# Attention in steps of two batches, with each batch's mask brought by a transfer

### What is the reference?

```python
def attention(x, Wq, Wk, Wv, Wo, ..., k_blocks, v_blocks, block_tables, kv_lens):
    q, k, v = ...                      # 8 query heads, 4 key heads, 32 wide; RMS norm and rotation
    k_blocks = k_blocks.at[blk, :, off, :].set(...)      # the new keys and values are written first
    v_blocks = v_blocks.at[blk, :, off, :].set(...)
    scores = einsum('bghtd,bgsd->bghts', qg, k_all) * SCALE
    allowed = (kpos <= pos) & (kpos > pos - 128)
    p = softmax(where(allowed, scores, -inf))
    return einsum('bghts,bgsd->bghtd', p, v_all) ... @ Wo.T

x = x + einsum('bct,bcd->bdt', x, L0_weights[idx0])
x = x + attention(x, ...)
x = x + (x @ W.T + ((x @ A[i].T) @ Bm[i].T) * s[i])
x = x + einsum('bct,bcd->bdt', x, L3_weights[idx3]) + bias[idx3]
```

### Which lines change?

A step takes two batches: 19 steps a phase for 36. Scores of a pair lie side by side in the banks, and VectorE waits for both. TensorE runs two scores, two transposes (of the pair two steps back), the finishing pieces of the step and then two weighted sums (three steps back); before, the pieces came after the weighted sum. A step may hold two pieces. There are four shifted and four pT buffers for three and two, the new ones in q_area, which is free in this part. The mask comes by a transfer on POOL's queue, with a semaphore for each of eight buffers; gathers start two batches later.

```diff
-LAG = 3
-STEPS = PB + LAG + 1
+NP = PB // 2
+STEPS = NP + 3
 VTR = (8, 8)
 VP = 8
-UNIT_AT = PB // 2 + LAG + 2
-
-PIECES = {0: ("y", 0), 1: ("y", 1), 3: ("lo", 0)}
-for _q in range(4):
-    PIECES[4 + 2 * _q] = ("x3", _q)
-    PIECES[5 + 2 * _q] = ("l3", _q)
+UNIT_AT = NP // 2 + 3
+PIECES = {0: (("y", 0),), 1: (("y", 1),), 2: (("lo", 0),), 3: (("x3", 0),), 4: (("l3", 0), ("x3", 1)),
+          5: (("l3", 1), ("x3", 2)), 6: (("l3", 2), ("x3", 3)), 7: (("l3", 3),)}
...
-        shifted = [cut(352 * s, 352).rearrange("p (j k) -> p j k", j=2) for s in range(3)]
+        shifted = [t.rearrange("p (j k) -> p j k", j=2)
+                   for t in (cut(0, 352), cut(352, 352), cut(704, 352), q_area[:, 1024:1376])]
         probs = [cut(1056 + 352 * s, 352).rearrange("p (j k) -> p j k", j=2) for s in range(PR)]
         normed = [cut(2464 + 352 * s, 352).rearrange("p (j k) -> p j k", j=2) for s in range(PR)]
-        pT = [cut(3872 + 512 * s, 512) for s in range(2)]
+        pT = [cut(3872, 512), cut(4384, 512), q_area[:, 0:512], q_area[:, 512:1024]]
...
-                    sp.wait_ge(S["s_done"], ph * PB + 22)
+                    sp.wait_ge(S["s_done"], ph * PB + 25)
...
                         at = pool.value_load(mask_at[0:1, bass.ds(ph * PB + b, 1)], min_val=0, max_val=OFFS)
-                        g.tensor_tensor(masks[b % 8], mask_wide[:, bass.ds(at, KEYS)],
-                                        cols[:, 15:16].broadcast_to([P, KEYS]), op=ALU.add).then_inc(S["mask_ready"], 1)
+                        pool.dma_start(masks[b % 8], mask_wide[:, bass.ds(at, KEYS)]).then_inc(S[f"mask_in{b % 8}"], 16)
...
-                        if b == 2:
+                        if b == 4:
...
-                        for n, v0, k0 in ((0, 2, 14), (1, 8, 17)):
+                        for n, v0, k0 in ((0, 4, 16), (1, 10, 19)):
...
+                    if step < NP:
+
+                        if step % 8 == 0:
+                            pe.wait_ge(S[f"q_in{step // 8}"], 16 * (ph + 1))
+                        if step or later:
+                            pe.wait_ge(S["shifted_done"], 2 * (ph * PB + 2 * step))
+                        for i in range(2):
+                            b = 2 * step + i
+                            for g in range(G):
+                                last = mm(bank[g // 2][64 * (g % 2):64 * (g % 2) + 64, KEYS * i:KEYS * i + KEYS],
+                                          q_heads[HD * g:HD * g + HD, 64 * b:64 * b + 64], kT[HD * g:HD * g + HD, b, :],
+                                          start=True, stop=True)
+                            last.then_inc(S["s_done"], 1)
...
+                    if 0 <= step - 2 < NP:
+                        for b in (2 * (step - 2), 2 * (step - 2) + 1):
+
+                            pe.wait_ge(S["norm_done"], 2 * (ph * PB + b + 1))
+                            if later or b >= 2:
+                                pe.wait_ge(S["pt_moved"], ph * PB + b - 1)
+                            elif b == 0:
+                                pe.wait_ge(S["vtr_moved0"], 8)
+                                pe.wait_ge(S["vtr_moved1"], 8)
+                            for c in range(2):
+                                for j in range(2):
+                                    last = nc.tensor.transpose(bank[2 + b % 2][0:KC, (2 * c + j) * P:(2 * c + j + 1) * P],
+                                                               normed[b % PR][:, j, c * KC:c * KC + KC], ident[:, :])
+                            last.then_inc(S["pt_done"], 1)
                     if later and step in PIECES:
-                        finish((2 * ph - 1, 1, ph), PIECES[step], False)
+                        for piece in PIECES[step]:
+                            finish((2 * ph - 1, 1, ph), piece, False)
                     if step - UNIT_AT in PIECES:
-                        finish((2 * ph, 0, ph + 1), PIECES[step - UNIT_AT], not later)
+                        for piece in PIECES[step - UNIT_AT]:
+                            finish((2 * ph, 0, ph + 1), piece, not later)
                     if not more and step == STEPS - 2:
                         end_y(0)
-                    if more and 0 <= step - PB < 3:
-                        transpose_keys(ph + 1, step - PB, True)
+                    if 0 <= step - 3:
+                        for b in (2 * (step - 3), 2 * (step - 3) + 1):
+                            pe.wait_ge(S["pt_moved"], ph * PB + b + 1)
+                            if later and b % 16 == 0:
+                                pe.wait_ge(S[f"v_half{b // 16}"], 32 * VP * ph)
+                            if b % 4 == 0 and (later or b):
+                                for half in range(2):
+                                    pe.wait_ge(S[f"o_moved{half}"], 8 * ph + b // 4)
+                            for c in range(2):
+                                for j in range(2):
+                                    last = mm(bank[4][64 * j:64 * j + 64, (b % 4) * P:(b % 4) * P + P],
+                                              vK[0:KC, c, b * G + 2 * j:b * G + 2 * j + 2, :].rearrange("p g d -> p (g d)"),
+                                              pT[b % 4][0:KC, c * 256 + j * P:c * 256 + j * P + P], start=c == 0, stop=c == 1)
+                            last.then_inc(S["av_done"], 1)
+                    if more and 0 <= step - NP < 3:
+                        transpose_keys(ph + 1, step - NP, True)
...
+                    if step < NP:
+                        for i in range(2):
+                            b = 2 * step + i
+                            if i == 0:
+                                dve.wait_ge(S["s_done"], ph * PB + b + 2)
+                            dve.wait_ge(S[f"mask_in{b % 8}"], 16 * (ph * (PB // 8) + b // 8 + 1))
+                            if i == 0 and b >= 4:
+                                dve.wait_ge(S["exp_done"], 2 * (ph * PB + b - 2))
+                            elif i == 0 and later:
+                                dve.wait_ge(S["exp_done"], 2 * (ph * PB))
+                            hold(dve)
+                            for j in range(2):
+                                v.tensor_tensor_reduce(out=shifted[b % 4][:, j, :], in0=bank[j][:, KEYS * i:KEYS * i + KEYS],
+                                                       in1=masks[b % 8], scale=-1.0, scalar=3.0e38, op0=ALU.add, op1=ALU.min,
+                                                       accum_out=neg_max[:, 2 * b + j:2 * b + j + 1]).then_inc(S["shifted_done"], 1)
...
+                    b = 2 * (step - 4) + 1
                     if b >= 0 and b % 4 == 3:
-
                         dve.wait_ge(S["av_done"], ph * PB + b + 1)
                         if later:
                             dve.wait_ge(S["y_done"], 4 * ph - 2 + 2 * (b // 16))
                         for g in range(2):
                             last = v.tensor_copy(*own_heads(b, g))
                         last.then_inc(S["o_moved0"], 1)
-                    if later and step - 1 in PIECES:
-                        finish((2 * ph - 1, 1, ph * PB - 16, ph), PIECES[step - 1], False)
-                    if step - 1 - UNIT_AT in PIECES:
-                        finish((2 * ph, 0, ph * PB, ph + 1), PIECES[step - 1 - UNIT_AT], not later)
-                    if more and 0 <= step - PB + 1 < 3:
-                        sort_keys(ph + 1, step - PB + 1, True)
-                    if more and 0 <= step - PB < 3:
-                        move_keys(ph + 1, step - PB, True)
+                    if 0 <= step - 1 < NP:
+                        for b in (2 * (step - 1), 2 * (step - 1) + 1):
+                            dve.wait_ge(S["exp_done"], 2 * (ph * PB + b + 1))
+                            v.reciprocal(p_inv[:, 2 * b:2 * b + 2], p_sum[:, 2 * b:2 * b + 2]).then_inc(S["inv_done"], 1)
+
+                            dve.wait_ge(S["inv_done"], ph * PB + b + 1)
+                            if b >= PR:
+                                dve.wait_ge(S["pt_done"], ph * PB + b - PR + 1)
+                            elif later:
+                                dve.wait_ge(S["pt_done"], ph * PB)
+                            for j in range(2):
+                                v.tensor_scalar(normed[b % PR][:, j, :], probs[b % PR][:, j, :], p_inv[:, 2 * b + j:2 * b + j + 1], 1.0,
+                                                ALU.mult, ALU.mult).then_inc(S["norm_done"], 1)
+                    if later and step in PIECES:
+                        for piece in PIECES[step]:
+                            finish((2 * ph - 1, 1, ph * PB - 16, ph), piece, False)
+                    if step - UNIT_AT in PIECES:
+                        for piece in PIECES[step - UNIT_AT]:
+                            finish((2 * ph, 0, ph * PB, ph + 1), piece, not later)
+                    if more and 0 <= step - NP + 1 < 3:
+                        sort_keys(ph + 1, step - NP + 1, True)
+                    if more and 0 <= step - NP < 3:
```

(83 more changed lines are left out.)

### Where does the old version spend its time?

One profiled execution on the slowest core, in us unless ns is written; L12 is line 12 of the kernel. 1 busy time (PEld: TensorE's weight loads), 2 busy tenths in 40 slices (PEclk: granted clock), 3 DMA queues, 4 the chain that ended last, 5 costly groups with the idle time before them and its releaser, 6 DMA issues.

```text
span 638.2 us, 12925 instructions
## 1 busy us (share of the span) xinstructions
PE 483.0 (76%) x3649; PEld 315.5 (49%) x3649; DVE 392.7 (62%) x1427; ACT 326.5 (51%) x953; POOL 257.6 (40%) x359
## 2 busy tenths in 40 slices
PE   0032798544654769989988998986998898998897
PEld 0021697433443645544564654562565565554565
DVE  6595599987399463574555585553566555466532
ACT  0210344234133574564674795672677575677561
POOL 4048266664754136860027862037852020122000
PEclk9985799867698785588999999996999999999999
DMA  4789775779986411457343787453586452250000
GB/s 122 107 268 390 270 220 183 201 286 392 404 291 226 156 30 45 118 188 241 64 117 75 170 227 281 84 122 77 128 206 228 150 116 65 38 108 2 10 26 33
DMA packets 125634, 103.14 MB, mean 162 GB/s; under 512 B 94179, under 2 KB 112339, under 8 KB 121592
## 3 DMA queue, kind: packets, MB, share of 16 engines
q1 hardware_dynamic: 105136, 48.92, 28.5%
q0 software_dynamic: 14480, 48.52, 22.4%
q10 hardware_dynamic: 5944, 4.84, 3.3%
HBM read 88.14 MB, written 39.14 MB: 199 GB/s over the span
## 4 chain that ended last, share of the span: by engine, by line
PE 40%; DVE 16%; DMA 13%; issue 12%; ACT 10%; POOL 4%; ACTq 2%; POOLq 2%; DVEq 0%; SPq 0%
PE bank L793 7%; PE bank L754 6%; PE bank L780 5%; DMA ring<-x_T 4%; PE bank L703 4%; PE bank L717 4%; PE bank L736 2%; ACT ring L1382 2%; ACT small L1399 2%; PE bank L709 2%; ACTq L1231 2%; DVE ring L994 2%; DVE ring L984 2%; DVE ring L1132 2%; PE bank L724 2%
## 5 line engine op out<-in xcount | busy, mean ns | idle before, releaser
L1132 DVE CUSTOM_DVE_ANT_0 ring<-bank,ring 128x176 f32<-128x176 f32 x256 | 77.1, 338 | 145.8 <-PE bank L754 114.4
L1382 ACT ACTIVATE ring<-ring 128x176 f32<-128x176 f32 x256 | 110.8, 434 | 107.1 <-DVE ring L1132 105.5
L576 POOL TENSOR_TENSOR ring<-mask_wide,cols 128x176 f32<-128x176 f32 x128 | 63.7, 502 | 169.6 <-DVE ring L1132 108.2
L793 PE MATMUL bank<-ring,arena 88*64 88x128 f32 x1024 | 90.2, 300 | 12.7 <-ACT small L1399 10.4
L780 PE MATMUL bank<-ident,ring 128*88 128x128 f32 x512 | 87.6, 297 | 0.0
L754 PE MATMUL bank<-arena,qT_ph 32*64 32x176 f32 x1024 | 73.8, 357 | 15.0 <-DVE ring L1132 8.1
L1154 DVE TENSOR_SCALAR ring<-ring 128x176 f32<-128x176 f32 x256 | 75.8, 338 | 4.6
L793 PEld LDWEIGHTS bank<-ring,arena 88*64 88x64 f32 x1024 | 57.9, 144 | 40.4 <-issue 24.5
L1392 ACT ACTIVATE ring<-bank 88x512 f32<-88x512 f32 x128 | 74.1, 579 | 1.8 <-PE bank L780 1.4
L780 PEld LDWEIGHTS bank<-ident,ring 128*88 128x88 f32 x512 | 53.1, 129 | 33.8 <-issue 19.8
L754 PEld LDWEIGHTS bank<-arena,qT_ph 32*64 32x64 f32 x1024 | 28.4, 139 | 62.5 <-issue 45.1
(11 more groups left out here) (215 smaller groups left out, 783.9 us busy)
## 6 DMA issues: line engine op xcount, KB each, us to landing
v_keys<-arena SPq DMA_DIRECT2D x3, 2816.0 KB, 12.0
arena<-v_keys SPq DMA_DIRECT2D x96, 88.0 KB
block_rows<-arena POOLq DMA_DIRECT2D x3, 2048.0 KB, 9.0
arena<-block_rows POOLq DMA_DIRECT2D x3, 2048.0 KB, 12.8
x_T<-ring SPq DMA_DIRECT2D x16, 256.0 KB, 2.2
ring<-x_T SPq DMA_DIRECT2D x16, 256.0 KB, 5.6
q_T<-ring SPq DMA_DIRECT2D x16, 256.0 KB, 5.6
qT_ph<-q_T SPq DMA_DIRECT2D x8, 512.0 KB, 4.2
```

Of the source, the lines that this page charges most:

```text
L576: g.tensor_tensor(masks[b % 8], mask_wide[:, bass.ds(at, KEYS)], cols[:, 15:16].broadcast_to([P, KEYS]), op=ALU.add).then_inc(S["mask_read ...
L793: last = mm(bank[4][64 * j:64 * j + 64, (b % 4) * P:(b % 4) * P + P], vK[0:KC, c, b * G + 2 * j:b * G + 2 * j + 2, :].rearrange("p g d -> ...
L1132: v.tensor_tensor_reduce(out=shifted[b % 3][:, j, :], in0=bank[j][:, 0:KEYS], in1=masks[b % 8], scale=-1.0, scalar=3.0e38, op0=ALU.add, op ...
L1382: s_.activation(probs[b % PR][:, j, :], shifted[b % 3][:, j, :], ACT.Exp, scale=-1.0, bias=neg_max[:, 2 * b + j:2 * b + j + 1], accum_out= ...
```

### What were the times without the change?

| | |
|---|---|
| time, median of 3 | 639.33 us (637.88 to 641.48) |
| profiled execution | 639.93 us, span 638.2 us |
| mean granted TensorE clock | 0.90 |
| attention phases, first to last score matmul | 219.5 to 613.9 us |

### Did it help?

The edit cost 0.97% of the run time.

The kernel takes 645.96 us (median of nine, 641.87 to 649.4) for 639.33 before: the ratio is 1.0097, with an interval of 1.0071 to 1.0124. The profiled execution took 641.87 us, a span of 640.1 us, which is the short end of the nine.

The account below looks back on a forecast made before the run. TensorE was taken to set the pace in the attention phases, with only its idle time changing: -7.4, -4, +12.6 and about +1 sum to +2 us on 639.33, forecast 641.5 us, range 625 to 658.

Parts of the forecast that it names:

- TensorE's idle time alone, by 2 us: Attention phases: TensorE sets the pace and the change alters only its idle time on the path, summing to +2 us.
- hidden by eight buffers: Mask on POOL's queue: 0.50 us of POOL becomes a transfer, which eight buffers ahead should hide.
- late masks behind gathers: POOL's queue: masks coming late behind gathers would cost more; no size given.
- the issue, estimated at 1.02 us: POOL: issuing a mask's transfer was estimated at the gathers' 1.02 us, replacing 0.50 us of POOL.
- A stall ahead of the weighted sum in every second step without a finishing piece: TensorE idles 1.9 us per place behind the longer chain to the moved heads; about 23 us for 10.4, +12.6.
- The wait ahead of x3: TensorE's 7.4 us ahead of x3 goes, as x3 comes a whole step after the low-rank product: -7.4.
- VectorE's hold on the scores: TensorE's 8.1 us wait ahead of the scores for VectorE's shift: half goes, -4, behind two transposes and two weighted sums.
- finishing pieces that cover the stalls and 629 us: Attention phases: pieces cover nearly all new stalls, waits ahead of x3 and scores go: 629 us; chance of faster 0.38.

### Why was the prediction right in its time and wrong in its reasons?

The kernel was forecast at 641.5 us, slower by 0.3%, and came out slower by 1.0%, 645.96 us. Time and direction hold by luck: they are the difference of two large effects, neither of which was in the sum. The forecast changed TensorE's idle time alone, by 2 us. In the attention phases of the two traces this idle time grew by 32.5 us (76.4 for 43.9), and TensorE's busy time, which was taken as unchanged, fell by 30.2 us (330.8 for 361.0).

**The main cause of the slowdown is the mask's transfer on POOL's queue.** It was taken as hidden by eight buffers, with late masks behind gathers left as a risk without a price. With POOL's addition put back, the two-batch kernel took 613.2 us: the transfer costs 33 us there (31 when each kernel is set against the kernel before that was measured beside it), and 27 us in the kernel with one batch a step (665.5 for 638.1). In the traces of the two-batch kernels, 27.1 of the 28.5 us between them fall in the three phases in which POOL gathers the next phase's keys and values; in the fourth the two ways of the mask are equal (79.8 and 80.3 us). This is the step that failed. It was not the issue, estimated at 1.02 us: it keeps POOL 0.56 us, hardly more than the addition's 0.50. But with the gaps a mask among gathers takes 0.88 us for 0.65, and in the first phase VectorE already waited 20.7 us for POOL before. Nor is an issued mask a mask in place: from the start of the issue, landing took 3.3 us in the median and up to 6.8, and 7.4 in the chain of waits.

- At three places of the trace the landing went with how busy the DMA engines were, and not with the number of gathers ahead on the queue. In the changed kernel, masks issued among gathers of values at 352 to 356 us landed within 2.0 us, with the engines 14% busy; masks among gathers of keys at 378 to 384 us took 5.5 to 6.0 us, with the engines 98% busy; and in the fourth phase, with no gathers, one took 4.6 us, with the engines 74% busy at 582 to 588 us. This was read from the trace and not tested.
- POOL's time: a filler that makes an addition as long as the transfer's issue cost the kernel with the addition 15 us. Only part of that can be POOL's pace, for the fills also made VectorE's normalizations longer (394 ns for 363), 7.9 us over the kernel, and VectorE waited for masks no longer than without (27.7 us for 27.1).
- The order on POOL: at batch 19 POOL waits for the keys' gathers, so the next masks stand behind that wait and behind three more gathers. With wait and gathers moved to batch 24, the transfer kept, the kernel took 625.1 us, 21 us less. POOL stops at that place with the addition too (5.2 us in the second phase, for 5.4), and the same move was not run there; so these 21 us are not shown to be a part of the 33.
- How the 33 us divide between POOL's pace, the stop and the landing stays open. A mask taken one place later, at the addition's pace, cost 4 us.
- Part of the loss is the granted clock (1.00 is 2.4 GHz): its mean was 0.89 in the second and third phase with the transfer, where TensorE stood idle for 24 and 13 us, and 0.94 and 0.95 with the addition, where it stood idle for 16 and 10; with the transfer it was busy 4 us longer in each for the same work, 8.2 of the 18.9 us by which the two phases are longer.

The Trainium skill, in "DMA: Bandwidth & Descriptors", section "Anatomy of one DMA — SWDGE (gpsimd) path", gives about 2.0 us fixed and the bytes at 436 GB/s, which is an estimate of 2.2 us for a mask of 88 KB. The trace comes near it with the shortest one (1.9 us), not with the median of 3.3 or the 6.8 of the latest. The same page of the Trainium skill, section "SWDGE vs HWDGE vs iDMA", has one queue for all of GpSimd's transfers; the trace has the masks' 11.5 MB on the gathers' queue (48.52 MB before, 60.06 after).

**What kept the slowdown small was also missing: steps of two batches make TensorE's own work shorter.** The sum priced the matmuls at their old durations and changed idle time alone. The two-batch step with the addition gains 25 us (613.2 for 638.1, ratio 0.9617). The fourth phase shows it at a granted clock of 1.00 in both kernels: it became 10.1 us shorter (80.3 for 90.4), and TensorE's busy time in it fell by 10.0 us (72.8 for 82.8), 9.6 of them in scores, transposes and weighted sums (48.6 for 58.2). Before, two rounds of weighted sum (L793), scores (L754) and transposes (L780) take 3.31 us, 575.47 to 578.78 (start, us, line):

```profile
575.47 0.66 PE L793 MATMUL bank<-ring,arena 88*64 88x128 f32 x8 [0.81 <-ACT small L1399]
576.05 0.53 PE L754 MATMUL bank<-arena,qT_ph 32*64 32x176 f32 x8
576.51 0.64 PE L780 MATMUL bank<-ident,ring 128*88 128x128 f32 x4
...
578.78 0.66 PE L793 MATMUL bank<-ring,arena 88*64 88x128 f32 x8
```

In the changed kernel, the same matmuls as one round of pairs take 2.79 us, 577.38 to 580.17:

```profile
577.38 1.09 PE L798 MATMUL bank<-ring,arena 88*64 88x128 f32 x16 [1.63 <-ACT small L1400]
578.41 0.83 PE L751 MATMUL bank<-arena,qT_ph 32*64 32x176 f32 x16
579.16 1.07 PE L777 MATMUL bank<-ident,ring 128*88 128x128 f32 x8
580.17 1.09 PE L798 MATMUL bank<-q_area,arena 88*64 88x128 f32 x16
```

That is 0.52 us for each of 64 pairs, an estimate of 33 us, next to 34.6 us less busy time in these three groups (217.0 for 251.6). Why a round of eight or sixteen alike matmuls runs closer than half as many was not tried.

**The terms that were in the sum came out near their size, one of them partly by luck.** A stall ahead of the weighted sum in every second step without a finishing piece was put at 1.9 us; the trace of the changed kernel has 1.63 in the fourth phase. Over the kernel with two batches and the addition, this idle time is 26.2 us for 12.7, where +12.6 was forecast. But the wait that the term was worked out from, for ScalarE's moves of the heads, grew only from 10.4 to 14.8 us; the other 11.4 us are three long waits for VectorE's moves of the heads, in the two phases in which VectorE itself waits longest for masks (15.5 and 7.7 us). The wait ahead of x3 (7.4 us) is gone as forecast, and VectorE's hold on the scores is 4.8 us for 8.1, where half was forecast. Not in the sum were 7.1 us ahead of the output projection, for 0.4 before, and 5.0 us ahead of the transposes, for none. In all, TensorE's idle time in the attention phases of that kernel is 57.9 us for 43.9, where 2 us more were forecast. The strongest way to the other side, finishing pieces that cover the stalls and 629 us, did not come about for the change as a whole; the two-batch steps alone went past it, by the shorter rounds and not by covered stalls.

### What carries over to other kernels?

Before work on an engine is turned into a transfer, ask what the issuing engine's program waits for at that place and how busy the DMA engines are then: here the same transfer landed in 1.9 us at best, and in 5.5 to 7.4 us where the keys were being gathered. Putting like matmuls of two steps side by side can shorten TensorE's own time, and that gain is to be read from the time between the starts of rounds, not from idle time. Where a change has two parts, price and test each: here one gained 25 us and the other lost 33.

### What was not expected of the hardware?

- Issuing an 88 KB transfer from one on-chip tile to another, at an address read from a table, keeps POOL 0.54 to 0.6 us, more than the addition that reads and writes the same 128x176 values (0.48). Behind POOL's stop in the second phase, with no gathers between, masks by transfer leave every 1.27 us and additions come every 0.82 us.
- A transfer of that size lands in 1.9 us at best, even with gathers issued just ahead on the same queue (352 to 356 us after, DMA engines 14% busy), and takes 5.5 to 7.4 us from the start of its issue where the engines are 73 to 98% busy.
- VectorE's normalization of 128x176 values took 313 ns in the mean with masks by transfer, 363 with POOL's additions and 394 with fills beside them: with two batches a step the transfer left VectorE 13 us less of this work (69.5 for 82.5), and 33 us more of waiting for masks (59.9 for 27.1).
- TensorE's time for the same matmuls fell by 16% (3.31 to 2.79 us) when two rounds were merged, at a granted clock of 1.00 in both.
